# Heads of the second attention layer kept dim by dim, and the first layer's scales worked out by sets of tiles

**Profiler page.** One profiled execution on the slowest core, in us unless ns is written; L12 is line 12 of the kernel. 1 busy time (PEld: TensorE's weight loads), 2 busy tenths in 40 slices (PEclk: granted clock), 3 DMA queues, 4 the chain that ended last, 5 costly groups with the idle time before them and its releaser, 6 DMA issues.

```text
span 655.6 us, 11418 instructions
## 1 busy us (share of the span) xinstructions
PE 488.8 (75%) x3655; PEld 393.5 (60%) x3656; DVE 366.4 (56%) x873; ACT 322.0 (49%) x716; POOL 177.0 (27%) x225
## 2 busy tenths in 40 slices
PE   5953332377888889888888889785641799999994
PEld 1422222264667767766766667574631688999994
DVE  3378995644558878878888787545337111111110
ACT  2564664344555666666666676552110344443440
POOL 1010000211133243243243243223111243344441
PEclk9995555575769989999999999998565699999998
DMA  8300000000000000000000000247706322100000
GB/s 224 131 2 0 0 0 0 0 1 1 0 2 1 9 8 15 10 3 14 14 0 14 14 1 15 92 211 303 300 16 233 126 66 69 47 15 1 0 0 0
DMA packets 8042, 32.10 MB, mean 49 GB/s; under 512 B 2747, under 2 KB 5361, under 8 KB 6766
## 3 DMA queue, kind: packets, MB, share of 16 engines
q1 hardware_dynamic: 4878, 27.62, 12.0%
q0 software_dynamic: 3136, 4.13, 2.3%
HBM read 31.14 MB, written 5.68 MB: 56 GB/s over the span
## 4 chain that ended last, share of the span: by engine, by line
PE 37%; DVE 22%; issue 18%; POOL 11%; ACT 5%; DMA 3%; DVEq 1%; POOLq 0%; ACTq 0%; SPq 0%
PE bank L760 8%; PE bank L744 6%; POOL small L1420 5%; PE bank L749 4%; POOL heads_mem L1479 3%; DVE rowmax L1242 3%; PE bank L457 3%; POOL heads_mem L1473 2%; ACT big L777 2%; PE bank L536 2%; DVE mean L1264 2%; DMA w_mem<-rows_dram,slot_i 2%; PE bank L611 2%; PE bank L601 2%; DVE factor L1282 1%
## 5 line engine op out<-in xcount | busy, mean ns | idle before, releaser
L777 ACT ACTIVATE big<-bank 125x500 f32<-125x500 f32 (+10 forms) x223 | 104.9, 514 | 163.7 <-PE bank L633 37.1
L1420 POOL TENSOR_TENSOR small<-small,cst 125x1 f32<-125x1 f32 (+1 forms) x52 | 38.3, 737 | 169.7 <-DVE small L1180 73.5
L1407 DVE SCALAR_TENSOR_TENSOR w_mem<-bank,w_mem 128x192 f32<-128x192 f32 x28 | 11.7, 418 | 105.1 <-PE bank L760 105.1
L760 PE MATMUL bank<-big,w_mem 128*128 x336 | 61.8, 334 | 0.0
L992 ACT ACTIVATE w_mem<-bank 128x384 f32<-128x384 f32 x56 | 24.4, 488 | 75.1 <-PE bank L749 75.0
L760 PEld LDWEIGHTS bank<-big,w_mem 128*128 128x128 f32 x336 | 53.9, 190 | 3.3
L1498 POOL DMA_INDIRECT w_mem<-rows_dram,slot_i x28 | 28.9, 1034 | 77.4 <-DVE w_mem L1407 65.3
L536 PE MATMUL bank<-big,w_mem 128*128 128x125 f32 x312 | 44.5, 307 | 6.6 <-ACT big L777 6.6
L536 PEld LDWEIGHTS bank<-big,w_mem 128*128 128x128 f32 x312 | 42.0, 219 | 10.1 <-ACT big L777 10.1
L611 PE MATMUL bank<-big 125*125 125x65 f32 x312 | 41.6, 297 | 8.3 <-ACT big L777 8.3
L611 PEld LDWEIGHTS bank<-big 125*125 125x125 f32 x312 | 40.1, 211 | 10.4 <-issue 10.4
(11 more groups left out here) (260 smaller groups left out, 995.2 us busy)
## 6 DMA issues: line engine op xcount, KB each, us to landing
big<-in_experts SPq DMA_DIRECT2D x8, 2304.0 KB, 10.0
rows_dram<-row SPq DMA_DIRECT2D x13, 219.7 KB
w_mem<-in_w_qkv SPq DMA_DIRECT2D x1, 1728.0 KB, 13.5
big<-in_w_in SPq DMA_DIRECT2D x1, 768.0 KB, 8.3
big<-in_frames SPq DMA_DIRECT2D x4, 156.2 KB
cst<-in_consts SPq DMA_DIRECT2D x1, 597.5 KB, 4.9
wo<-in_w_out SPq DMA_DIRECT2D x1, 576.0 KB, 14.0
w_mem<-rows_dram,slot_i POOLq DMA_INDIRECT x28, 2.1
```

Of the source, the lines that this page charges most:

```text
L760: mm = pe.matmul(bank[5 + p % 2][:, 0:DIM], hidT[p % 2][:, at * SLOTS:(at + 1) * SLOTS], big[:, bass.ds(own + (FF + REST + f * DIM), DIM)] ...
L777: return act.activation(out_, in_, ACT.Copy)
L1420: g.tensor_tensor(small[0:ROWS, a + n:a + 2 * n], small[0:ROWS, a:a + n], C("minus_half", ROWS)[:, 0:n], ALU.pow)\
```

**Timings so far.**

| what | value |
|---|---|
| median of 3 runs (lowest, highest) | 653.53 us (651.68, 656.46) |
| the profiled execution, its time and its span | 657.39 us, 655.6 us |
| busy: TensorE, VectorE, ScalarE, GpSimd | 488.8, 366.4, 322.0, 177.0 us |
| last statistics of the first stage end (VectorE, L1056) | 43.39 us |
| VectorE, GpSimd busy from 66 to 114 us (second stage) | 39.51, 0.12 of 48 us, TensorE clock 0.50 |
| TensorE, VectorE, ScalarE, GpSimd busy from 260 to 360 us (main stage) | 85.81, 81.32, 66.46, 35.86 of 100 us, clock 1.00 |
| the main stage's waits of TensorE in those 100 us | 13.0 us, all for ScalarE's copies (L777) |

**Task.**

```python
# layer 0 attention: every head of q, k, v is divided by its own L1 norm,
# then by ONE mean over all tokens, then rounded to -1, 0, 1
def _absmean_quant(x):
    s = jnp.mean(jnp.abs(x)) + EPS
    u = x / s
    q = _ste(jnp.round(jnp.clip(u, -1.0, 1.0)), u)
    return (q, s)
def _l1norm(x):
    return x / (jnp.sum(jnp.abs(x), axis=-1, keepdims=True) + EPS)
...
q_q, q_s = _absmean_quant(_l1norm(q))
k_q, k_s = _absmean_quant(_l1norm(k))
v_q, v_s = _absmean_quant(_l1norm(v))

# layer 1 attention: mean and variance over the 12 heads, for each of 64 dims
product = jnp.einsum('bhij,bhjd->bhid', attn, v)
mean = jnp.mean(product, axis=1, keepdims=True)
variance = jnp.var(product, axis=1, ddof=1, keepdims=True)
log_probs = -0.5 * (LOG2PI + jnp.log(variance) - 0.5 * (product - mean) ** 2 / variance)
log_probs = jnp.sum(log_probs, axis=-1) - jnp.sum(jnp.log(jnp.sqrt(variance)), axis=-1)
out = jnp.einsum('bhij,bhjd->bhid', log_probs[..., None] * attn, v)
out = out.transpose(0, 2, 1, 3).reshape(b, n, h * d)
return out @ w_out + b_out
```

**Patch.** In layer 1 the products of a head are written to PSUM with a stride of six elements, so that six heads stand side by side for each dim; the products, the deviations and the rows of the output weight follow that order. In layer 0 the scales are worked out in three sets of tiles (6, 6 and 1), partly on GpSimd and partly inside the first stage; GpSimd also multiplies q, k, v by their scales (`units`) and clips v (`values`) in the second stage. The absolute sums of the feed-forward weights move from ScalarE to VectorE ahead of the first stage, and ScalarE rounds these weights ahead of the second one. TensorE gets seven matmuls at the start whose results nobody reads, and makes the fused weights ahead of the last mel product. The loads of four vectors wait for the feed-forward weights. Several semaphores are joined into two (`weights`, `weights_mm`). Blank lines, the hunks that only rename semaphores and allocate tiles, and the moved loads, sums and logarithm are left out here.

```diff
@@ -400,15 +405,23 @@
...
+                    pe.matmul(bank[3][:, 0:256], logmel[:, 0:128], logmel[:, 0:256], start=True, stop=True)
+            pe.wait_ge(sem("filled"), 1)
+            unread(4)
             pe.wait_ge(sem("in_tok"), 32)
@@ -426,27 +439,26 @@
...
             mel(2)
-            mel(3)
...
...
-                mm.then_inc(sem("w_fused_mm"), 1)
+                mm.then_inc(sem("weights_mm"), 1)
+            mel(3)
@@ -608,7 +622,8 @@
...
                 for n, head in enumerate(ORDER1):
-                    mm = pe.matmul(bank[3 + head // 6][0:ROWS, (head % 6) * 65:(head % 6 + 1) * 65],
+                    by_head = bank[3 + head // 6][0:ROWS, 0:390].rearrange("p (d h) -> p h d", h=6)
+                    mm = pe.matmul(by_head[:, head % 6, :],
                                    probsT[:, n * ROWS:(n + 1) * ROWS], vx[:, head, :],
                                    start=True, stop=True)
                 mm.then_inc(sem("pv1_mm"), 1)
@@ -813,12 +828,15 @@
...
-            act.wait_ge(sem("in_ffn"), 32)
-            act.activation(win16[:, :, :], win_raw, ACT.Abs, accum_out=COLSUM[0:KC, 1:2])\
-                .then_inc(sem("colsum"), 1)
-            act.activation(wout16[:, :, :], wout_raw, ACT.Abs, accum_out=COLSUM[:, 2:3])\
-                .then_inc(sem("colsum"), 1)
+            act.wait_ge(sem("ffn_scales"), 1)
+            act.activation(win_raw, win_raw, ACT.Copy, scale=R_W[0:KC, 0:1], bias=ROUND)\
@@ -1010,26 +1015,29 @@
...
+            v.wait_ge(sem("in_ffn"), 32)
+            v.tensor_reduce(COLSUM[0:KC, 1:2], win_raw, AX.XY, ALU.add, apply_absolute_value=True)\
+                .then_inc(sem("colsum"), 1)
+            v.tensor_reduce(COLSUM[:, 2:3], wout_raw, AX.XY, ALU.add, apply_absolute_value=True)\
+                .then_inc(sem("colsum"), 1)
@@ -1042,6 +1050,22 @@
...
+            def groups(a, k):
+                lo, hi = L1_GROUPS[k]
+                return a[:, lo * 3 * HEADS:hi * 3 * HEADS]
+            def spread(k):
+                lo, hi = L1_GROUPS[k]
+                v.wait_ge(sem("moments"), hi)
+                v.tensor_scalar(var0[:, lo:hi], moments[:, lo:hi, 1], 1e-5, None, ALU.add)\
+                    .then_inc(sem("var0"), 1)
+            def invert(k):
+                v.wait_ge(sem("l1_scaled"), k + 1)
+                v.reciprocal(groups(l1inv, k), groups(l1unit, k)).then_inc(sem("l1_inv"), 1)
             for t in range(NT):
                 v.wait_ge(sem("h0"), t + 1)
@@ -1054,59 +1078,63 @@
...
-            v.wait_ge(sem("moments"), NT)
-            v.tensor_scalar(var0[:, :], moments[:, :, 1], 1e-5, None, ALU.add).then_inc(sem("var0"), 1)
-            v.wait_ge(sem("l1sum"), NT)
-            v.wait_ge(sem("rstd0"), 1)
-            link(v.tensor_scalar(rstd0[:, :], rstd0[:, :], S_W[0:ROWS, :], None, ALU.mult))
-            sums = l1sum.rearrange("p t n -> p (t n)")
-            by_row = lambda a: a.rearrange("p (t n) -> p t n", t=NT)
-            row_scale = rstd0[:, :].unsqueeze(2).to_broadcast([ROWS, NT, 3 * HEADS])
-            link(v.tensor_tensor(l1sum, l1sum, row_scale, ALU.mult))
-            link(v.tensor_scalar(l1unit, sums, 1e-5, None, ALU.add))
-            link(v.reciprocal(l1inv, l1unit))
-            link(v.tensor_tensor(l1ratio, sums, l1inv, ALU.mult))
-            by_kind = l1ratio.rearrange("p (t g n) -> p g t n", t=NT, g=3)
-            v.tensor_reduce(PART1[0:ROWS, :], by_kind[:, :, 0:NT - 1, :], AX.XY, ALU.add)\
-                .then_inc(sem("l1_parts"), 1)
-            v.tensor_reduce(PART2[0:ROWS, :], by_kind[:, :, NT - 1, :], AX.X, ALU.add)\
-                .then_inc(sem("l1_parts"), 1)
...
-            link(v.tensor_tensor(by_row(l1inv), by_row(l1inv), row_scale, ALU.mult))
-            link(v.tensor_tensor(
-                l1unit.rearrange("p (t g n) -> p t g n", t=NT, g=3),
...
+                    spread(0)
+                if t == 8:
+                    invert(0)
+                if t == 11:
+                    spread(1)
+            spread(2)
+            v.wait_ge(sem("weights_mm"), 6)
             link(v.tensor_scalar(S_IN, bank[6][:, 0:1], 1.0 / (2 * HID0 * DIM), 1e-5, ALU.mult, ALU.max))
             link(v.tensor_scalar(S_OUT, bank[6][:, 1:2], 1.0 / (HID0 * DIM), 1e-5, ALU.mult, ALU.max))
             link(v.tensor_scalar(UP_GATE[:, 0:1], S_IN, 1.0 / 127, None, ALU.mult))
             link(v.tensor_scalar(UP_GATE[:, 1:2], S_IN, -1.0 / 127, None, ALU.mult))
             link(v.tensor_scalar(OUT_127, S_OUT, 1.0 / 127, None, ALU.mult))
             v.reciprocal(R_W[:, 0:2], scal[:, 1:3]).then_inc(sem("ffn_scales"), 1)
+            v.wait_ge(sem("l1sum"), NT)
+            link(v.tensor_scalar(groups(l1sum.rearrange("p t n -> p (t n)"), 2),
+                                 groups(l1sum.rearrange("p t n -> p (t n)"), 2),
+                                 S_W[0:ROWS, :], None, ALU.mult))
+            invert(1)
+            v.wait_ge(sem("l1_inv"), 2)
+            by_kind = l1inv.rearrange("p (t g n) -> p g t n", t=NT, g=3)
+            v.tensor_reduce(PART1[0:ROWS, :], by_kind[:, :, 0:NT - 1, :], AX.XY, ALU.add)\
+                .then_inc(sem("l1_parts"), 1)
+            v.wait_ge(sem("rstd0"), 3)
+            v.tensor_scalar(groups(l1unit, 2), l1sum[:, NT - 1, :], rstd0[:, NT - 1:NT], 1e-5,
+                            ALU.mult, ALU.add).then_inc(sem("l1_scaled"), 1)
+            invert(2)
+            v.wait_ge(sem("l1_inv"), 3)
+            v.tensor_reduce(PART2[0:ROWS, :], by_kind[:, :, NT - 1, :], AX.X, ALU.add)\
+                .then_inc(sem("l1_parts"), 1)
+            v.wait_ge(sem("weights_mm"), 7)
+            link(v.tensor_scalar(S_QKV, bank[7][:, 8:11], -1e-5 / (TOKENS * DIM), 1.0 / D0 + 1e-5,
+                                 ALU.mult, ALU.add))
+            link(v.reciprocal(R_QKV, S_QKV))
+            v.wait_ge(sem("l1_pool"), 9)
+            for lo, hi in ((0, 1), (1, NT)):
+                v.tensor_tensor(
+                    l1unit.rearrange("p (t g n) -> p t g n", t=NT, g=3)[:, lo:hi],
+                    l1ratio.rearrange("p (t g n) -> p t g n", t=NT, g=3)[:, lo:hi],
+                    R_QKV[0:ROWS, :].unsqueeze(1).unsqueeze(3).to_broadcast([ROWS, hi - lo, 3, HEADS]),
+                    ALU.mult).then_inc(sem("l1_unit"), 1)
+            v.wait_ge(sem("in_vec"), 64)
             def ternary(t):
-                link = chain(v, "ternary_step", t, 2)
-                link(v.tensor_tensor(
-                    unit.rearrange("p (g d) -> p g d", d=D0),
-                    tile_of(qkv, t).rearrange("p (g d) -> p g d", d=D0),
-                    tile_of(unit3, t).unsqueeze(2).to_broadcast([ROWS, 3 * HEADS, D0]), ALU.mult))
-                link(v.tensor_scalar(whole, unit, ROUND, ROUND, ALU.add, ALU.subtract))
+                v.wait_ge(sem("unit"), t + 1)
+                at_least(v, sem("values16"), t)
+                at_least(v, sem("qk_ternary"), t)
+                v.tensor_scalar(whole, unit, ROUND, ROUND, ALU.add, ALU.subtract).then_inc(sem("whole"), 1)
+                v.wait_ge(sem("whole"), t + 1)
                 at_least(v, sem("qk_turned"), t)
                 v.tensor_scalar(qk_pad.rearrange("p (g w) -> p g w", w=32)[:, :, 0:D0],
                                 whole[:, 0:2 * DIM].rearrange("p (g d) -> p g d", d=D0),
                                 1.0, -1.0, ALU.min, ALU.max).then_inc(sem("qk_ternary"), 1)
-                v.tensor_scalar(tile_of(v16, t), whole[:, 2 * DIM:3 * DIM], 1.0, -1.0,
-                                ALU.min, ALU.max).then_inc(sem("values16"), 1)
             def mask0(t):
                 v.wait_ge(sem("scores0_mm"), 4 * (t + 1))
@@ -1120,7 +1148,7 @@
             link2 = link
-            v.wait_ge(sem("abs0_mm"), 1)
+            v.wait_ge(sem("weights_mm"), 8)
             link2(v.tensor_reduce(INT_SUM, bank[5][:, 0:NT], AX.X, ALU.add))
             link2(v.scalar_tensor_tensor(GAIN, S_QKV[:, 0:1], D0 ** -0.5, S_QKV[:, 1:2], ALU.mult, ALU.mult))
             link2(v.tensor_tensor(S_A, INT_SUM, GAIN, ALU.mult))
@@ -1249,27 +1277,28 @@
                 link = chain(v, "heads_step", t, 2, own=1)
                 v.wait_ge(sem("pv1_mm"), t + 1)
-                pv = bank1234[0:ROWS, 2:4, 0:390].rearrange("p b (h d) -> p b h d", d=D1 + 1)
+                pv = bank1234[0:ROWS, 2:4, 0:390]
                 rs = rsum[:, :].rearrange("p (b h) -> p b h", b=2)
-                link(v.reciprocal(rs.unsqueeze(3), pv[:, :, :, D1:D1 + 1]))
+                link(v.reciprocal(rs, pv[:, :, 384:390]))
                 at_least(v, sem("gated_turned"), t)
-                v.tensor_tensor(prod.rearrange("p (b h d) -> p b h d", b=2, h=6), pv[:, :, :, 0:D1],
-                                rs.unsqueeze(3).to_broadcast([ROWS, 2, 6, D1]), ALU.mult)\
+                v.tensor_tensor(prod.rearrange("p (b d h) -> p b d h", b=2, h=6),
+                                pv[:, :, 0:384].rearrange("p b (d h) -> p b d h", h=6),
```

(127 more changed lines are left out.)

58 lines of the change are left out of this document (18 added, 40 removed).

**Forecast.** VectorE was taken to bound the second stage and to work alone between the stages; in the main stage TensorE was 86% busy, waiting only for ScalarE. 653.5 - 10.5 (second stage) - 5 (between) - 4 (main) = 634 us, range 624 to 646.

**Effect.** The kernel now needs 4.0% less time.

The changed kernel took 627.42 us (median of 5 runs, 625.84 to 635.38) against 653.53 us (5 runs, 651.02 to 663.03), a ratio of 0.9599 with a 95% interval of 0.9547 to 0.965. Runs more than 1.5% above the fastest of the same kernel (here 635.38 and 663.03 us) count in the medians and spreads of this document, but not in its ratios.

The account below looks back on a forecast made before the run.

Parts of the forecast that it names:

- The second stage was foretold to fall: Layer 0's second stage: moving multiply and clip from VectorE to GpSimd saves about 0.8 us a tile, 10.5 us over thirteen.
- A cycle of 2.7 us: Second stage: GpSimd's multiply (about 1.4 us) and clip (about 0.5 us) alternate with VectorE's 0.46 us rounding, some 2.7 us.
- Between the stages about 7.5 us were to remain: Last statistics to first multiply: with half the reciprocal and most multiplies inside the first stage, 12.8 us falls to about 7.5.
- VectorE works alone in this stretch: Between the stages: the 12.8 us from 43.39 to 56.22 us were taken as VectorE working alone, including a 3.08 us reciprocal.
- the first stage starts about 1 us earlier but carries 1.7 us more: First stage of layer 0: a start about 1 us sooner, set against 1.7 us of added work there.
- saved: 5 us: Total saving forecast for the stretch between the stages, after counting the first stage's earlier start and added work.
- two of the sums over heads were to fall to about 950 ns: Main stage: two sums reading at a stride of 64 fall from 1472 to about 950 ns, 1 us a tile off VectorE.
- may lose some: Main stage: the third sum over heads, at 953 ns with neighbouring elements, now reads at a stride of six; loss given no size.
- TensorE is 86% busy and waits only for ScalarE, so I count 0.3 us a tile: Main stage: of the 1 us a tile off VectorE only 0.3 us counts, 4 us in all with the ramps.
- TensorE's strided writes to PSUM should cost nothing: Layer 1's heads in the main stage: writing products with a stride was expected to add no TensorE time.
- The way to slower that was named: Main stage: GpSimd's two passes each 1.5 us longer with rows of six, 39 us in all, 673 us; slower by over 1% 0.04.

**Why the prediction was right, and where it was not.**

The prediction was 634 us with a range of 624 to 646 us, and the measured 627.4 us lie in the range, against 653.5 us before. The main cause of the measured gain is that everything ahead of the main stage got shorter: 20 of the 27 us between the two profiles lie before the first row maximum of the main stage. The largest single part is the 1.0 us a tile that GpSimd took over from VectorE in the second stage of layer 0: with the scaling multiply and the clip of v put back on VectorE alone, the kernel took 636.2 us against 626.2 us beside it. Layer 1's heads kept dim by dim, the first half of the change, are worth 4 us at most. With the heads alone put back the kernel was still 25.9 us faster than the kernel before; the changed kernel was 26.1 us faster when first timed and 29.2 us when timed again. With the VectorE work back as well, putting the heads back made 638.2 us out of 636.2 us, in overlapping runs.

- The second stage was foretold to fall from 3.60 to about 2.8 us a tile, 10.5 us in all, with GpSimd's multiply at about 1.4 us and its clip at 0.5 us. It fell to 2.64 us; the stage is 10.4 us shorter in the trace and 10.0 us in the timed comparison. GpSimd's multiply took 1.16 us and its clip 0.51 us. The mechanism was right: VectorE's list for a tile was full, and from the third tile on each tile saves 0.96 us of the 1.0 us taken off. That the sum was met so closely is partly luck. A cycle of 2.7 us, which the prediction had worked out, gives 0.9 us a tile and not the 0.8 us that it used; but the step from the first tile to the second got 0.5 us longer (1.73 to 2.23 us), because VectorE waits 1.38 us there for GpSimd's multiply, and this had not been counted.
- Between the stages about 7.5 us were to remain of 12.8 us up to the first multiply. 6.9 us remained. That VectorE works alone in this stretch was misread: it stood idle 2.7 us of the 12.8 us for GpSimd's power of -0.5 and 1.1 us for TensorE. Smaller sets cut the first wait to 0.7 us, and these 2.0 us are more than the 1.2 us off the reciprocal. With nearly all scales worked out behind the first stage (sets of 1, 11 and 1 tiles) this stretch was 2.8 us longer, so the work inside the first stage is shown to help.
- Mis-sized was the term "the first stage starts about 1 us earlier but carries 1.7 us more". In the first profile it started 4.5 us earlier, in a second one of the same kernel 7.2 us, and it carried 0.4 us more. The seven matmuls that nobody reads were not counted at all: with them the mel matmuls take 500 instead of 871 ns. With them alone left out the first q, k, v matmul started at 23.8 us, against 20.3 and 17.6 us with them and 24.75 us before the change, so all else together gives the 1 us that was foretold; the whole time was 631.6 us, 4 to 5 us above the changed kernel's 627.4 and 626.2 us, or 1 to 5 us when each is compared with the kernel before as timed beside it. The work inside the first stage mostly vanished because a tile there takes 1.29 us, of which VectorE waits 0.2 us for ScalarE's copy: behind the inserted reciprocal VectorE ran at 0.99 us a tile until it had caught up. So "saved: 5 us" should have been 9.3 us by the first profile, and these 4.3 us are most of the 6.6 us between 634 and 627.4.
- In the main stage two of the sums over heads were to fall to about 950 ns, and did (948 and 945). That the third "may lose some" was too mild: it went from 953 to 1528 ns and ate the whole gain of one of the others. GpSimd's two passes, for which the prediction had no price, got faster, 1814 to 1543 ns.
- The step "TensorE is 86% busy and waits only for ScalarE, so I count 0.3 us a tile" failed, and that its 4 us came near what the heads gave is luck. Where the granted clock stays at 1.00, a tile of the main stage fell by 0.9 us, from 24.2 to 23.3 us. A likely reason, argued from the program's order and not tried by itself, is that ScalarE's copies stand behind VectorE's and GpSimd's chain over the heads, so that waits for ScalarE were partly waits for that chain. One more reduction of 0.5 us a tile on VectorE raised the 23.3 us to 23.6 us, so VectorE's order of work does count. But of 12 x 0.9 = 11 us at most 4 us reached the end. Part of the rest is in the clock: each of six profiles at 23.3 us a tile has, behind the fifth tile, one or two of 26.0 or 27.6 us at a granted clock of 0.87 or 0.81; none of the five profiles at 23.6 or 24.2 us has one there (one has 26.2 us in the fifth itself). The kernel with the extra reduction took 624.9 us, no longer than without it. Why the clock falls in one of those tiles and not in the others isn't settled, nor whether the period is what decides it.
- That TensorE's strided writes to PSUM should cost nothing was right: the matmul that writes with a stride of six fp32 elements takes 273 ns in the median, as it did without the stride (247 ns shortest and 442 ns longest, both alike too). The Trainium skill, page SBUF — State Buffer (section Door 1: The DMA port swizzle), says that any non-contiguous access pattern in PSUM significantly slows down matmuls. These rows, in which the pattern is that of the write, differ from that, and the measurement decides.
- The way to slower that was named, GpSimd slow on rows of six elements, did not come: their 1814 ns fell to 1543 ns.

**What to carry to other kernels.**

Look first for the stages in which one engine's list is full while another is idle: there work moved over is worth nearly its full length (0.96 us a tile for 1.0 us of work here, and 10.0 us at the end for the 10.1 us that the stage lost with the work back), while in a stage where four engines are 30 to 86% busy a shorter chain may shorten the period and still be partly taken back by tiles at a lower clock (0.9 us a tile, 11 us in all, became 4 us or less). A layout moves the cost of a stride from one reader to another, so price all readers: here two got 0.5 us faster and one 0.6 us slower. Where TensorE sits idle at the start of a kernel, a few matmuls that nobody reads can bring the first real ones to their faster pace (500 instead of 871 ns here, in eight profiles of nine). Before you call a stretch an engine's own work, look at its idle time: 3.8 of 12.8 us that looked like VectorE's work were waits.

**What the runs showed of the hardware.**

- VectorE's reduction of 768 fp32 elements takes 948 to 953 ns where the elements it adds lie together or in runs of six, 1472 ns at a stride of 64 and 1528 ns at a stride of six elements: the short stride costs as much as the long one. The Trainium skill, page SBUF — State Buffer (section Door 1: The DMA port swizzle), says that SBUF has lines of 16 bytes and that each access which crosses to a new one pays. Strides of 24 and 256 bytes both cross one each time, so the trace agrees (1528 and 1472 ns against 948 ns).
- The same elementwise pass of GpSimd over 125x768 fp32 takes 1543 ns with each element of the small operand repeated along the innermost six elements, and 1814 ns with the small operand running along the innermost 64. Only the access patterns differ.
- In eleven profiles the mel matmul has two paces, 500 and 871 ns in the median. The seven matmuls ahead of it brought the fast one in eight profiles of nine; both profiles without them have the slow one.
- GpSimd's power of -0.5 over 125 rows takes 0.56 us for one column, 1.33 to 1.36 us for six and 2.45 us for 13.
- A kernel whose VectorE works 0.5 us more in each tile of the main stage kept a granted clock of 0.98 over that stage in two profiles of two (279 us long); without it two profiles have 0.95 and 0.93 (284 and 287 us). The link is not proved: another kernel, without the extra work and with layer 0's scaling back on VectorE, had 0.98 and 277 us in one profile and 0.95 and 284 us in another.
